# The seam into the attention stage: the first pair's products one unit behind its exponentials, two maxima units of the second pair in the block before, and two constant matmuls behind the first scores

### Which function is being tuned?

```python
xn = _layernorm(x)
queries, keys, values = (xn @ Wq), (xn @ Wk), (xn @ Wv)          # each (1, 2048, 16, 8)
energy = einsum('nqhd,nkhd->nqkh', queries, keys)
attention = softmax(energy / sqrt(8), axis=keys)
s = einsum('nqkh,nkhd->nqhd', attention, values).reshape(n, s, e) @ Wo + bo
g = silu(six_layers(xn))
return x + s * g
```

### What does the change do?

NEXT_SCORED = 3 and NEXT_REDUCED = 2 count the second pair's maxima units whose scores and whose reductions are issued in block A. Before, two were scored and none reduced there. In block B, TensorE now begins with exponential scores 0 and 1 of the first pair, then the scores of maxima unit 3, then two matmuls into bank 0 of ps_e whose result is not read. The products of units 0 and 1 of the first pair now follow exponential scores 3 and 5 (before: 5 and 7); maxima unit 6 follows exponential scores 7. Three sets keep the fixed order from issuing anything twice.

```diff
--- before.py
+++ after.py
@@ -45,6 +45,7 @@
 CHUNK = TILES * P // BANK
 UNITS = OWNT * CHUNK
 SRING = 2
+NEXT_SCORED, NEXT_REDUCED = 3, 2
 ERING = 3
 PSLOTS = 8
 TURN = 7
@@ -52,7 +53,7 @@
 FINISHED = (slice(0, 4), slice(4, 6), slice(6, 8))
 FIRST_HEADS = {1: (0, 0), 2: (0, 1), 3: (1, 0), 4: (1, 1)}
 FIRST_SQUARES = {7: (0, 0), 9: (0, 1), 11: (1, 0), 13: (1, 1)}
-IDLE_EACH, IDLE_LAST, IDLE_SEAM = 2, 3, 3
+IDLE_EACH, IDLE_LAST, IDLE_SEAM, IDLE_FIRST = 2, 3, 3, 2
 LOW_PIECE = 256
 XN_ACT = 2
 VCOL = GD + 1
@@ -378,6 +379,11 @@
                 dve.wait_ge(p_max, u + 1)
                 dve.tensor_reduce(part[:, 0, t, :, c:c + 1], ps_s[:, u % SRING], AX.X, ALU.max).then_inc(v_max, 1)
 
+            def reduce_next(c):
+                u = UNITS + c
+                dve.wait_ge(p_max, u + 1)
+                dve.tensor_reduce(part[:, 1, 0, :, c:c + 1], ps_s[:, u % SRING], AX.X, ALU.max).then_inc(v_max, 1)
+
             zeros()
             for i in range(CHUNKS + 1):
                 for stage, j in ((sums, i), (square_sums, i - 1), (means, i), (variances, i - 1), (centered, i),
@@ -401,6 +407,8 @@
                     split_first_x()
             dve.wait_ge(first["v_const"], 1)
             negated_maxima(dve, 0, part, nmax, mcols, maxima)
+            for c in range(NEXT_REDUCED):
+                reduce_next(c)
 
         @block.scalar
         def _(act):
@@ -555,6 +563,8 @@
                     keep_clock(ps[:, VBANK[0], :], IDLE_EACH)
             keep_clock(ps[:, VBANK[0], :], IDLE_LAST)
             turn_maxima()
+            for u in range(UNITS + SRING, UNITS + NEXT_SCORED):
+                scores(u)
             pe.wait_ge(a_v, CHUNKS)
             keep_clock(ps[:, VBANK[3], :], IDLE_SEAM)
 
@@ -679,7 +689,7 @@
         @block.vector
         def _(dve):
             def reduce(n, i):
-                if n == 0:
+                if n == 0 or UNITS * n + i < UNITS + NEXT_REDUCED:
                     return
                 u = UNITS * n + i
                 dve.wait_ge(p_max, u + 1)
@@ -788,11 +798,20 @@
                     pe.wait_ge(a_exp if what == "exp" else a_max, at + 1)
                 return n % ERING
 
+            def keep_clock(count):
+
+                for _ in range(count):
+                    pe.matmul(ps_e[:, 0, :], ident_r[:], qs[:, 2:4, :].rearrange("p g q -> p (g q)"), start=True, stop=True)
+
             def scores(n, i):
-                if n == 0 or UNITS * n + i < UNITS + SRING:
-                    return
-                if (n, i) == (1, SRING):
-                    exp_scores(0, 0)
+                if (n, i) == (1, NEXT_SCORED - 1):
+                    for k in range(2):
+                        exp_scores(0, k)
+                    scores(1, NEXT_SCORED)
+                    keep_clock(IDLE_FIRST)
+                if n == 0 or UNITS * n + i < UNITS + NEXT_SCORED or (n, i) in scored:
+                    return
+                scored.add((n, i))
                 u = UNITS * n + i
                 if n % 2 == 0 and i == 0:
                     pe.wait_ge(k_in[n // 2], 16 * len(KEY_PARTS))
@@ -834,15 +853,16 @@
                     for done in range(SLOT_DUOS, DUOS - 2):
                         outputs(done)
 
-            started = [False]
+            scored, written, multiplied, behind = set(), set(), set(), {3: 0, 5: 1, 9: 2}
 
             def exp_scores(n, k):
 
-                if (n, k) == (0, 0) and started[0]:
-                    return
+                if (n, k) in written:
+                    return
+                written.add((n, k))
+                after = k
                 i, k = k // 2, k % 2
                 w = UNITS * n + i
-                started[0] = True
                 if i == 0 and k == 0:
                     pe.wait_ge(a_max, n + 1)
                 for jj in range(2):
@@ -853,9 +873,16 @@
                                    qs[rows, n // 2, :], start=True, stop=True)
                     if k == 1:
                         mm.then_inc(p_exp, 1)
+                if n == 0 and after == 7:
+                    scores(1, 6)
+                if n == 0 and after in behind:
+                    products(0, behind[after])
 
             def products(n, i):
                 w = UNITS * n + i
+                if w in multiplied:
+                    return
+                multiplied.add(w)
                 if w == 0:
                     pe.wait_ge(v_zeros, 1)
                 if i == 0:
```

### Where does the old version spend its time?

One profiled execution on the slowest core, in us unless ns is written; L12 is line 12 of the kernel. 1 busy time (PEld: TensorE's weight loads), 2 busy tenths in 40 slices (PEclk: granted clock), 3 DMA queues, 4 the chain that ended last, 5 costly groups with the idle time before them and its releaser, 6 DMA issues. The chain is left out here.

```text
span 517.1 us, 14145 instructions; the slowest of 8 cores (512.5 to 517.1 us)
## 1 busy us (share of the span) xinstructions
PE 476.2 (92%) x5044; PEld 351.3 (68%) x5044; DVE 430.1 (83%) x913; ACT 433.7 (84%) x883; POOL 262.3 (51%) x244
## 2 busy tenths in 40 slices
PE   1989999999789999999989789999999999999983
PEld 1644454445468878888867568788888888887763
DVE  7777699994699899998969799999989998999652
ACT  4645788997789998999969989899999999988754
POOL 4506000004667755676734777647666776656500
PEclk9995799999999999999999999999999999999997
DMA  8648600000044321422630146304424331333110
GB/s 222 157 76 270 199 1 1 3 1 1 9 116 124 90 68 51 124 64 72 200 83 2 54 111 186 107 13 114 123 60 154 82 84 51 121 83 82 48 37 11
DMA packets 22996, 44.65 MB, mean 86 GB/s; under 512 B 4944, under 2 KB 7264, under 8 KB 22640
## 3 DMA queue, kind: packets, MB, share of 16 engines
q1 hardware_dynamic: 21728, 41.90, 29.1%
q0 software_dynamic: 480, 1.40, 0.9%
q10 hardware_dynamic: 720, 0.46, 0.3%
HBM read 19.23 MB, written 0.13 MB: 37 GB/s over the span
## 5 line engine op out<-in xcount | busy, mean ns | idle before, releaser
L1082 POOL TENSOR_TENSOR rotn<-rot,rnorm 128x512 f32<-128x512 f32 x82 | 84.9, 1047 | 44.8 <-ACT rnorm L1314 41.1
L1078 POOL TENSOR_TENSOR rot<-rot 128x512 f32<-128x512 f32 x40 | 51.1, 1277 | 61.7 <-DVE rot L1132 61.5
L762 ACT ACTIVATE prob<-ps_e 128x512 f32<-128x512 f32 x128 | 69.3, 596 | 11.3 <-PE ps_e L852 9.7
L686 DVE TENSOR_REDUCE part<-banks 128x2 f32<-128x1024 f32 x56 | 66.3, 1220 | 8.6 <-PE banks L803 7.8
L1334 ACT ACTIVATE kT<-turns,halves 128x512 f32<-128x512 f32 x84 | 53.5, 695 | 9.6 <-PE turns L1393 8.5
L1404 PE MATMUL banks<-w_hi,x_hi 128*128 128x512 f32 x120 | 56.3, 469 | 3.5 <-issue 2.8
L1132 DVE TENSOR_TENSOR rot<-banks,tab 128x256 f32<-128x256 f32 x156 | 58.0, 413 | 0.0
L1129 DVE TENSOR_TENSOR rot<-banks,tab 128x512 f32<-128x512 f32 x78 | 53.2, 683 | 4.2 <-POOL tab L1065 2.2
L1393 PE MATMUL turns<-ident,rotn 128*128 128x128 f32 x328 | 47.2, 276 | 7.8 <-POOL rotn L1082 5.8
L1071 POOL TENSOR_TENSOR rot<-rot 128x512 f32<-128x512 f32 x38 | 48.0, 1280 | 4.5 <-DVE rot L1132 4.5
L1404 PE MATMUL banks<-w_hi,x_lo 128*128 128x512 f32 x120 | 47.4, 395 | 0.0
(11 more groups left out here) (184 smaller groups left out, 1129.5 us busy)
## 6 DMA issues: line engine op xcount, KB each, us to landing
big<-big SPq DMA_DIRECT2D x120, 128.0 KB, 2.3
w_raw<-in_lqkv SPq DMA_DIRECT2D x18, 512.0 KB, 4.0
big<-big SPq DMA_DIRECT2D x80, 64.0 KB, 2.0
wo_sb<-in_lwo SPq DMA_DIRECT2D x6, 512.0 KB, 4.8
w_sb<-in_lw SPq DMA_DIRECT2D x6, 384.0 KB, 5.2
ks<-w_hi SPq DMA_DIRECT2D x6, 256.0 KB, 5.1
w_sb<-in_lw SPq DMA_DIRECT2D x6, 192.0 KB, 5.2
xin<-in_x_all SPq DMA_DIRECT2D x4, 256.0 KB, 5.5
```

The source lines that it names most:

```text
L686: dve.tensor_reduce(part[:, n % 2, i // CHUNK, :, i % CHUNK:i % CHUNK + 1], ps_s[:, u % SRING], AX.X, ALU.max).then_inc(v_max, 1)
L762: act.activation(prob[:, u % PSLOTS], ps_e[:, ESLOT["exp", u] % ERING], ACT.Exp, scale=GD ** -0.5).then_inc(a_exp, 1)
L1078: pool.tensor_tensor(rot[:, 1, HEADS[h]], rot[:, 1, HEADS[h]], rot2[:, 1, HEADS[h]], ALU.add).then_inc(g_addk[h], 1)
L1082: pool.tensor_tensor(rotn[:, part, HEADS[h]], rot[:, part, HEADS[h]], rnorm[:, part, HEADS[h]].unsqueeze(2).broadcast_to([P, PAIRS, HD]), ...
```

### What were the times without the change?

| what | value |
|---|---|
| time, median of 3 runs | 519.18 us (518.15 to 520.28) |
| time of the profiled execution | 519.08 us |
| its span on the slowest core | 517.1 us |
| spans of the 8 cores | 512.5 to 517.1 us |
| busy in the span: TensorE | 476.2 us (92%) |
| busy: ScalarE | 433.7 us (84%) |
| busy: VectorE | 430.1 us (83%) |
| exponentials (L762), 128 of them | 69.3 us, 596 ns each |
| maxima reductions in block B (L686), 56 of them | 66.3 us, 1220 ns by the page |

### Did it help?

About level: a run takes 0.44% less time than it did.

Over 11 executions of each kernel the time went from 518.6 us (516.82 to 522.16) to 516.27 us (513.91 to 518.02). The ratio is 0.9956 with a 95% interval of 0.9938 to 0.9974: a gain of 0.44% that is clear of the noise; its interval reaches from 0.26% to 0.62%. The profiled execution took 516.62 us. In a second comparison, on another occasion, the same change measured 0.998 (0.9949 to 1.0012), an interval that includes no change at all; experiment 6 shows what differed. Executions in which the cores of one die stayed behind the others at a lower clock are left out of every comparison here.

The account below looks back on a forecast made before the run. No engine bounds the kernel around the change; a chain across the seam does. With 0.7 us net and 1.5 to 2 us by the clock on core 7, the slowest span is about 514.3 us: 516.4 us, 8 in 10 between 513.8 and 519.2.

Parts of the forecast that it names:

- The idle time of VectorE and the wait of TensorE: At the seam: two reductions (2.36 us) move into VectorE's idle 2.93 us of block A; TensorE's 1.10 us wait goes.
- The price at the end of block A: End of block A: the added score unit, at full clock, gives back about half of its 0.77 us, some 0.4 us.
- The head start: Start of block B: ScalarE's exponentials start 0.7 us earlier net, on every core.
- The clock: TensorE behind the seam: if the denser start keeps the clock up, core 0 gains up to 4.6 us, core 7 1.5 to 2.
- The sum: Whole kernel: the slowest core sets about 514.3 us of span, or 516.4 us of device time.
- The chances: Whole kernel: faster by over 0.5% 0.52, within 0.5% 0.43, slower by over 0.5% 0.05.
- The way to the other side: Behind the seam: the clock falls all the same, slightly later, added work eats up the head start; 520 us, no own chance.

Follow-up runs that it names:

- experiment 6: The changed kernel unaltered, measured a second time against the kernel before, on the chip of another run: ratio 0.998 (0.9949 to 1.0012).

### Why was the prediction right, and where a term was mis-sized?

The main cause of the measured gain is the denser start of block B (the attention stage), which does two things. First, TensorE's clock no longer falls in the first microseconds behind the seam between the blocks: before, it went to 1.2 GHz there on all 8 cores for 3.4 to 20.5 us, after, on none. Second, the exponentials start earlier and run without gaps. The two were told apart by a kernel with the old order and five unread matmuls in TensorE's wait of 1.10 us: on the five cores where its clock stayed at 2.4 GHz behind the seam, block B took 90.9 to 91.2 us, against a median of 93.2 us before and 89.4 us with the change. So the clock is worth about 93.2 - 90.9 = 2.3 us on the median core, and the head start about 90.9 - 89.4 = 1.5 us.

Point by point:

- **The idle time of VectorE and the wait of TensorE.** Predicted: two reductions move into VectorE's idle 2.93 us at the end of block A, and TensorE's wait of 1.10 us goes. This came as predicted. VectorE's idle time is 1.11 us now, and TensorE's wait for a reduction (1.10 or 1.11 us on all 8 cores before) is gone on all 8. With these two reductions and the third score unit put back into block B and all else as in the change, the wait is there again (0.99 us on the core read), the clock fell on 8 of 8 cores, and the profiled execution took 522.36 us (one execution, against a median of 518.33 us for before).
- **The price at the end of block A.** Predicted: 0.4 us for the added score unit. From the start of the negated maxima's last operation (34.19 us before, 33.99 us after) to block B's first VectorE instruction (37.29 and 37.53) it went from 3.10 to 3.54 us on core 0: 0.44 us.
- **The head start.** Predicted: 0.7 us net. This is the term that was mis-sized. Block B is 1.5 us shorter at the same clock, less the 0.44 us: about 1.1 us net. From the first weight load to the first exponential it was 39.53 - 37.17 = 2.36 us on core 0, and is 37.95 - 37.41 = 0.54 us, 1.82 us less. The estimate took off only the wait of 1.10 us. It left out that exponential scores 1, without which ScalarE cannot start, had stood behind a score unit of the second pair as well. On core 1, whose clock was still at 2.4 GHz there, the same stretch went from 2.10 to 0.54 us, 0.46 us more than the wait, and a score unit takes 0.50 us at this clock; on core 0, at half speed, it is 0.72 us more, with 0.77 us for the unit. Lines of core 0 before, then after:

```profile
34.19 0.17 DVE L207 TENSOR_TENSOR mcols<-nmax,mcols 128x4 fp32r<-128x4 f32 x1
...
37.17 0.21 PEld L852 LDWEIGHTS ps_e<-qs,ks 32*128 32x128 f32 x2 [0.70 <-ACT qs L472]
```

```profile
33.99 0.17 DVE L208 TENSOR_TENSOR mcols<-nmax,mcols 128x4 fp32r<-128x4 f32 x1
```

- **The clock.** Predicted: if the denser start holds the clock, core 0 gains up to 4.6 us, and core 7 1.5 to 2 us. At the seam it held. On core 7 block B went from 92.7 to 89.4 us, of which 92.7 - 90.9 = 1.8 us are the clock's, within the estimate. On core 0 it went from 97.4 to 89.4 us, and the clock's part is 97.4 - 90.9 = 6.5 us, more than the estimate. That had been the difference to core 3, whose clock had fallen too, for 3.4 us: this alone hid 91.8 - 90.9 = 0.9 us. A microsecond at the low level cost some (97.4 - 91.8) / (20.5 - 3.4) = 0.33 us: block B took 91.8 us with 3.4 us of it and 97.4 us with 20.5 us. The Trainium skill, TensorE: Matmul & The Clock Gate, section "What's actually happening", says that the default state is the throttled one and that activity releases it. The trace agrees as far as it goes: behind a wait of 1.10 us the clock fell on 8 of 8 cores, and with that wait filled by work without use on 3 of 8.
- **The sum.** Predicted: the slowest core sets about 514.3 us of span, 516.4 us of time. Measured: 513.8 us of span in the profiled execution, 516.27 us as median. That the number is so near is in part luck, as terms that were off cancelled. The prediction had core 7 as the last one, with 2.2 to 2.7 us gained. Core 7 gained 6.6 us of span (517.0 to 510.4), 3.3 us of it in block B; it also had two falls of 3.4 us at 282 and 296 us before and none there after, in a part that the change does not touch. The last cores were others: core 5, whose clock fell late for a reason that the prediction did not have (below), and core 2, which entered block B 0.9 us or more behind all others. Measured side by side on one chip, the median core gained 2.4 us (514.3 to 511.9) and the slowest of eight 1.05 us (517.05 to 516.0). The terms of block B alone would give 1.5 + 2.3 - 0.44 = 3.4 us on the median core.
- **The chances.** Slightly more weight was put on a gain over 0.5% than on one within 0.5%; 0.44% came out, with an interval (0.9938 to 0.9974) on both sides of that bound, and 0.2% in the second comparison. So the outcome that had the slightly smaller chance is the likelier one by the measurements.
- **The way to the other side.** Predicted: the clock falls all the same and the head start is eaten up, 520 us. At the seam this did not happen. A part of it happened later, by a way that was not foreseen. The head start moves VectorE's cast of the second pair's negated maxima (four elements in each partition) from between 47.8 and 49.8 us to between 45.1 and 46.4 us, into the time in which GpSimd subtracts weights. Of the 16 cores in the profiles of two executions of the changed kernel the cast (0.17 us before) took 0.30 to 0.32 us on ten, 1.70 us on one and 2.36 to 2.37 us on five. On those five, and on no other, the clock then fell to 1.2 GHz for 3.4 to 6.8 us, and block B took 92.0 to 93.5 us in place of 89.4. Part of that is TensorE's wait for the cast itself, 1.93 or 1.94 us on the four of the second profile: on the core with the cast of 1.70 us TensorE waited 1.27 us, the clock stayed up, and block B took 90.3 us.

That last mechanism was tested directly: with GpSimd's last third of the subtractions put behind the cast, every cast took 0.17 us, no clock fell in the first 25 us of block B, the slowest core came down to a median of 512.4 us, and the ratio to before was 0.9901 (0.9873 to 0.9929). The change by itself measured 0.9956 and, in a second comparison, 0.998; a cast of 2.36 us or more stood on one of 8 cores in the profile of the first and on four in that of the second. Set beside each other, though measured on different occasions, this is 0.44% and 0.2% against 1.0%: an estimate is that half or more of what the change brings was given back by the collision, on the slowest core.

The change has four parts: two maxima units moved into block A, the first pair's exponential scores 0 and 1 ahead of all else, two unread matmuls behind them, and products one unit earlier. With the moved maxima left out the clock fell on all 8 cores. Without the unread matmuls and the earlier products six of 8 fell at the seam (ratio 0.997, 0.9939 to 1.0001). Without the two unread matmuls alone three fell, each for 17 us (0.9993, 0.9961 to 1.0025); with the products alone at their old places two, for 3.4 us each (0.995, 0.9921 to 0.9979). In the two profiles of the whole change, and in that with GpSimd's work moved as well, no core of 24 fell at the seam. So, with the other parts as they are, the clock does not hold without the moved maxima. What the unread matmuls and the earlier products bring in time stays open, as the intervals with and without them overlap, and the new first order was never taken back by itself.

### What carries over to other kernels?

Where a block ends in a wait for all engines, look at which engine idles there although its next inputs are ready, and pull that work across; and then look at what TensorE does in the first microseconds behind the seam, as a wait of one microsecond there can cost several by the clock (1.10 us of waiting and 6.5 us by the clock on the worst core here). On eight cores the time is that of the unluckiest, so a measure that only makes a fall rarer can move the median core and leave the time as it is (without the unread matmuls the median core gained 2.65 us, and the slowest 0.1 us); count the cores that fell. After every head start ask what the work now runs beside: small VectorE operations that had come after GpSimd's came beside them here, and the fix was to move GpSimd's work, which could end about 2 us later without cost.

### What did the runs show of the hardware that was not expected?

- A VectorE cast from 128x4 to 128x4 elements lasted 2.36 us beside GpSimd's back-to-back subtractions (0.69 us each), in place of 0.17 us. On core 5 of the changed kernel, timelines of VectorE and GpSimd:

```profile
45.12 2.36 DVE L206 CAST mcols<-nmax 128x4 fp32r<-128x4 f32 x1
```

```profile
43.30 3.46 POOL L670 TENSOR_TENSOR w_lo<-w_raw,w_hi 128x256 fp32r<-128x256 f32 x5
46.73 0.71 POOL L674 TENSOR_TENSOR tab<-rope_sb,scales 128x256 f32<-128x256 f32 x1
```

  It began at 45.12 and ended at 47.48 us, just behind GpSimd's last instruction of the run (46.73 + 0.71 = 47.44). The Trainium skill, SBUF — State Buffer, section "Who interferes with whom", says that VectorE and GpSimd share a pair of ports as an exclusive lock, that casts can need it, and that the one that comes second blocks fully. The trace agrees that it blocks. By one instruction of the other engine it would be an estimate of at most 0.7 us, from the length of a subtraction; measured were 2.36 us, so the wait went on over several instructions. It ended when GpSimd left a gap: on core 4 the cast of 1.70 us, begun at 45.41, ended at 47.11 us, behind GpSimd's run (42.92 + 4.17 = 47.09) and before its last product (47.20):

```profile
42.92 4.17 POOL L670 TENSOR_TENSOR w_lo<-w_raw,w_hi 128x256 fp32r<-128x256 f32 x6
47.20 0.73 POOL L674 TENSOR_TENSOR tab<-rope_sb,scales 128x256 f32<-128x256 f32 x1
```

```profile
45.41 1.70 DVE L206 CAST mcols<-nmax 128x4 fp32r<-128x4 f32 x1
```

  The large maxima reductions (1.22 us) did not get longer beside the same work.
- What decides whether the cast is caught long or short stays open: on core 0 it took 0.31 us and the subtraction behind it 0.65 us, on core 5 2.36 and 0.17 us, with starts 0.01 us apart (45.13 and 45.12 us).
- Two cores of the kernel without the unread matmuls waited the same 0.57 us at the seam, and still differed: the clock of one fell for 17 us, that of the other not at all. So the granted clock of one core in one execution is no verdict on an order of work.
